# Every third low weight part of the first expert layer made by GpSimd instead of VectorE

**Profile.** The page is one execution under the profiler, slowest core; times in us unless marked ns, Lnnn a source line. Parts: engine busy times, 40 slices in busy tenths (PEclk is TensorE's granted clock), DMA queues, the critical chain, the costliest instruction groups (busy, mean ns, idle before and its releaser), DMA issues.

```text
span 1062.4 us, 23280 instructions
## 1 busy us (share of the span) xinstructions
PE 809.5 (76%) x8466; PEld 604.5 (57%) x8467; DVE 623.8 (59%) x1435; ACT 371.1 (35%) x735; POOL 230.8 (22%) x190
## 2 busy tenths in 40 slices
PE   3978996587898877772877999964310999999993
PEld 2535554543456666661533566644310999999992
DVE  2555774447654555554476588836785556655652
ACT  2214553132231222221221466652513444443440
POOL 2100000000004666653110000000002345445432
PEclk9996997588899999996887699995555999999997
DMA  5990000372341222226497000018616243343334
GB/s 180 130 143 7 2 3 29 133 242 85 109 147 56 79 79 79 79 79 200 71 143 90 2 2 2 3 36 288 237 40 217 56 73 70 68 72 70 68 64 109
DMA packets 78765, 96.76 MB, mean 91 GB/s; under 512 B 14384, under 2 KB 64560, under 8 KB 78672
## 3 DMA queue, kind: packets, MB, share of 16 engines
q1 hardware_dynamic: 64656, 70.69, 27.5%
q0 software_dynamic: 12096, 22.82, 9.4%
q10 hardware_dynamic: 1952, 2.39, 0.7%
HBM read 63.09 MB, written 19.92 MB: 78 GB/s over the span
## 4 chain that ended last, share of the span: by engine, by line
PE 53%; DVE 20%; DMA 9%; issue 7%; another core or an unknown queue 5%; ACT 2%; SPq 2%; DVEq 1%; ACTq 0%; POOLq 0%; POOL 0%
PE bank L757 11%; PE bank L770 10%; PE bank L552 5%; PE bank L573 4%; PE bank L521 3%; PE bank L675 3%; PE bank L666 3%; DVE neg_max L1108 2%; PE bank L482 2%; DMA arena<-in_ctxT 2%; PE bank L669 2%; PE bank L493 2%; DVE arena L1321 2%; PE bank L539 2%
## 5 line engine op out<-in xcount | busy, mean ns | idle before, releaser
L757 PE MATMUL bank<-arena 128*128 128x128 f16 x3024 | 303.8, 220 | 3.3 <-DVE arena L1326 3.3
L770 PE MATMUL bank<-arena 128*128 x1224 | 282.5, 274 | 6.4 <-DVE arena L1334 3.4
L757 PEld LDWEIGHTS bank<-arena 128*128 x3024 | 264.5, 99 | 20.5 <-issue 4.3
L1454 POOL DMA_INDIRECT arena<-xn_d,get_i x87 | 88.9, 1021 | 553.6 <-DVE arena L1321 512.6
L1108 DVE TENSOR_REDUCE neg_max<-bank 128x2 f32<-128x512 f32 (+1 forms) x192 | 125.2, 685 | 29.2 <-PE bank L521 28.3
L770 PEld LDWEIGHTS bank<-arena 128*128 128x128 f16 x1224 | 119.9, 98 | 19.4 <-issue 17.8
L1010 ACT ACTIVATE arena<-bank,arena 128x128 f32<-128x128 f32 x312 | 86.4, 378 | 124.7 <-DMA arena<-in_exp_b 65.3
L893 ACT ACTIVATE arena<-bank 128x1024 f32<-128x1024 f32 x96 | 96.5, 1026 | 11.1 <-PE bank L539 10.8
L1464 POOL DMA_INDIRECT sum_d<-arena,put_i x39 | 64.1, 1644 | 111.8 <-DVE arena L1347 101.6
L742 PE MATMUL bank<-consts,arena 128*128 128x128 f32 x174 | 36.1, 292 | 66.8 <-DVE arena L1321 34.7
L521 PE MATMUL bank<-arena 48*128 48x128 f16 (+1 forms) x512 | 69.2, 270 | 12.1 <-DVE bank L1146 7.6
(11 more groups left out here) (156 smaller groups left out, 1119.9 us busy)
## 6 DMA issues: line engine op xcount, KB each, us to landing
arena<-arena SPq DMA_DIRECT2D x96, 128.0 KB, 6.3
arena<-in_exp_up SPq DMA_DIRECT2D x16, 512.0 KB, 3.9
arena<-in_exp_up SPq DMA_DIRECT2D x5, 1024.0 KB, 7.9
arena<-in_exp_dn SPq DMA_DIRECT2D x5, 1024.0 KB, 7.6
arena<-in_exp_b SPq DMA_DIRECT2D x39, 128.0 KB
arena<-in_ctxT SPq DMA_DIRECT2D x8, 512.0 KB, 7.0
xn_d<-xn_buf SPq DMA_DIRECT2D x8, 512.0 KB, 3.0
arena<-in_exp_dn SPq DMA_DIRECT2D x16, 256.0 KB, 4.2
```

Source lines behind the costliest of these rows:

```text
L757: last = mm(upP[u][:, m // (UB // 2), m % (UB // 2) * P:(m % (UB // 2) + 1) * P], weights(e, 0, w, k * UPW[l] + m * P, P), rowsT[u][x][:, ...
L770: last = mm(yP[u], hidT[u][x][:, k], weights(e, 1, w, k * D, D), start=n == 0, stop=n == n_second - 1)
L1454: pool.indirect_dma_start(rows[i % 2], None, xn_d[l], bass.IndirectOffsetOnAxis(ap=get_i[:, i:i + 1], axis=0)).then_inc(s["rows_in"][i % 2 ...
```

**Old kernel.**

- median of three runs (lowest, highest): 1055.82 us (1053.41, 1058.79)
- profiled execution, its own time: 1064.2 us
- its span in the trace: 1062.4 us
- TensorE matmul busy in the span: 809.5 us, 76%
- VectorE busy: 623.8 us, 59%
- GpSimd busy: 230.8 us, 22%
- line 1321, both layers: 32 operations, 26 of them in a group of 50.6 us, mean 1956 ns
- shared expert, first matmul to first row transpose: 218.72 to 327.22 us

**Computes.**

```python
logits = jnp.einsum('btc,ec->bte', x, router_w)
top_vals, top_idx = jax.lax.top_k(logits, TOP_K)
gates = jax.nn.sigmoid(top_vals)
...
gu = jnp.einsum('nc,ech->neh', xf, gate_up_w)
gate, up = jnp.split(gu, 2, axis=-1)
h = jax.nn.silu(gate) * up
out_all = jnp.einsum('neh,ehc->nec', h, down_w)
moe = jnp.einsum('ne,nec->nc', w_full, out_all).reshape(Bb, Tt, C)
sg = jnp.einsum('btc,sc->bts', x, shared_gate_w)
su = jnp.einsum('btc,sc->bts', x, shared_up_w)
shared = jnp.einsum('bts,cs->btc', jax.nn.silu(sg) * su, shared_down_w)
return moe + shared
```

**Patch.** In the first layer the pieces 2, 5, 8, 11 and 14 are cut by GpSimd: one operation multiplies the staged piece by 64 in place, a second one subtracts the high part and writes f16. These stand in GpSimd's program after the bias adds of line 1441 and before the gathers. All that waited for VectorE's count of low parts waits for both counts.

```diff
             if l == 0:
                 s["hid_v"] = sem("hid_v_0")
+                s["w_lo_pool"], s["w_scaled"] = sem("w_lo_pool_0"), sem("w_scaled_0")
...
+        def cut_done(eng, l, q):
+
+            by_pool = (q + 1) // 3 if l == 0 else 0
+            after(eng, B[l]["w_lo"], q + 1 - by_pool)
+            if by_pool:
+                eng.wait_ge(B[l]["w_lo_pool"], by_pool)
...
                     if q >= 3:
-                        sp.wait_ge(s["w_lo"], q - 2)
+                        cut_done(sp, 0, q - 3)
...
-                pe.wait_ge(s["w_lo"], PIECES)
+                cut_done(pe, l, PIECES - 1)
...
-                    cut_low(0, c * SHB + m)
+                    if (c * SHB + m) % 3 != 2:
+                        cut_low(0, c * SHB + m)
...
+                if l == 0:
+                    for q in range(2, PIECES, 3):
+                        pool.wait_ge(s["w_hi"], q + 1)
+                        high, low = (wts[0][:, ds(q * 2 + part, 1)].rearrange("p o c -> p (o c)") for part in range(2))
+                        pool.tensor_scalar(staged[0][q], staged[0][q], WS, None, ALU.mult).then_inc(s["w_scaled"], 1)
+                        pool.wait_ge(s["w_scaled"], q // 3 + 1)
+                        pool.tensor_tensor(low, staged[0][q], high, ALU.subtract).then_inc(s["w_lo_pool"], 1)
                 S = NS[l]
                 pool.wait_ge(s["xn_kept"], NC * 16)
                 pool.wait_ge(s["routed"], 5)
...
-                pool.wait_ge(s["w_lo"], PIECES if l == 0 else PIECES - 2)
+                cut_done(pool, l, PIECES - 1 if l == 0 else PIECES - 3)
```

**Effect.** Change in run time: +1.8%.

The changed kernel took 1075.43 us, the median of eight runs (1071.27 to 1078.17), against 1056.31 us (1053.41 to 1059.18) for the kernel before: a ratio of 1.0177, 95% interval 1.0151 to 1.0203. It is slower by some 19 us. The profiled execution of after took 1071.08 us, with a span of 1069.2 us; that of before was above all eight of its timings, so the two spans are not subtracted here, but single stages are.

The account below looks back on a forecast made before the run. The prediction took the shared expert to be bound by TensorE's products and, between chunks, VectorE's routing, with the low cuts off the path. Its terms, 0 - 0 + 0, gave 1056.0 us, no measurable change, range 1051 to 1062 us.

Parts of the forecast that it names:

- No gain from the five cuts taken off VectorE: In the shared expert, five cuts of 1.75 us leave VectorE, none on the path, so the gain is about 0.
- GpSimd needs about 7.0 us for a piece, 3.5 us for each operation: First layer's low cuts: estimated by width from 2348 ns for 128x1024, four times VectorE's time for a piece.
- The last piece on GpSimd (14) ends later, but within the slack before the experts: Before the experts: GpSimd ends near 322, first gather about a microsecond later, which fits into the two left.
- The sum "0 - 0 + 0": Whole kernel: no gain from VectorE's cuts and no price from GpSimd's delays, so 1056.0 us.
- its first sentence: In the shared expert, waits run through TensorE and, between chunks, VectorE's routing; the low cuts lie beside.
- The way to slower that the prediction held strongest, 1063 us: GpSimd's two operations take 14 us, rows come 6 us after the residual add, VectorE's routing slows a microsecond or two.

**Why the prediction was wrong.**

The main cause: operations of GpSimd hold VectorE's back, and at two of the five pieces given to GpSimd (a piece is one expert's weights) VectorE was on the path, in the routing that it works out between the chunks of the shared expert. The changed kernel took 1075.43 us instead of 1056.31 (ratio 1.0177, interval 1.0151 to 1.0203). With the same five pieces on GpSimd, but the pieces 5 and 8 moved away from VectorE's routing, the ratio was 1.0013 (0.9983 to 1.0042). With those two pieces alone on GpSimd it was 1.0107 and, in a second timing, 1.0119; with the other three alone 1.0006.

- **No gain from the five cuts taken off VectorE (8.75 us of its time): right.** With all five on GpSimd and no meeting in the routing, the kernel was not faster (1.0013).
- **GpSimd needs about 7.0 us for a piece, 3.5 us for each operation: right in the sum.** Its two operations took 4.08 and 3.09 us where nothing disturbed them, so two errors of half a microsecond cancelled; they took up to 6.03 and 4.25 us where VectorE was there first.
- **The last piece on GpSimd (14) ends later, but within the slack before the experts: right that it costs nothing, too small in the delay.** The first gather of token rows was to begin about a microsecond later. It began 1.73 us before VectorE's last add into the residual, before the change 4.70 us, so it came 3.0 us later; GpSimd needed 8.4 us for that piece, as VectorE's last cut held up its subtraction, and the gather begins 0.9 us behind the piece's end, which the forecast left out. The first matmul of the experts still came 2.51 us behind the first transpose of gathered rows (2.52 before).
- **The sum "0 - 0 + 0" (no gain, no price): this step failed.** The prediction entered GpSimd's work as time of GpSimd alone and left VectorE's routing at its old durations, although its first sentence named the routing as part of the path. In the changed kernel VectorE's time there grew by 3.02, 2.85, 3.01 and 2.77 us in four places, 11.65 us together, and TensorE waited 11.7 us longer for it. The missing term was as large as the whole forecast range, 1051 to 1062 us.
- **The way to slower that the prediction held strongest, 1063 us, had the right mechanism and mis-sized it.** It had VectorE's routing slowed by "a microsecond or two" beside piece 8, and laid the rest on a late last piece. The routing lost 5.8 us at piece 8 and 5.9 us at piece 5, which the prediction did not see at all, and with pieces 2, 11 and 14 on GpSimd, the last one among them, the ratio was 1.0006.

The Trainium skill, "SBUF — State Buffer", section "SBUF: two separate sides", says that VectorE and GpSimd share one pair of ports as an exclusive lock: of a GpSimd operation and a VectorE operation that has two SBUF inputs or runs in a two-port mode, the one that starts first has the pair for its whole instruction, and the other blocks. The trace agrees on both sides: an operation of VectorE over 47 columns took 3.24 us instead of 0.22 behind a scaling by GpSimd, and a scaling by GpSimd that came behind VectorE's one-hot compare took 6.03 us instead of 4.08. In one point the trace differs: the held operation of VectorE ended at 251.28 us, 0.8 us before the recorded end of the scaling (252.08), so not the whole of GpSimd's operation was paid for.

Not all of the 19 us is located. The shared expert grew by 11.0 us in the trace, and by the timings the two pieces in the routing bring 1.1% to 1.2%, some 11 to 13 us. The whole change was 3.6 us above the kernel with those two pieces alone on the same chip, with overlapping intervals; in their traces the shared expert differs by 0.7 us only. A candidate for the rest, not shown, is the attention of the second layer described below.

**What to carry to other kernels.**

Before work is given to GpSimd, mark in the timeline what VectorE does in the stretch where it will run, and whether VectorE is on the path there; in these traces GpSimd's work was free only where VectorE had slack or was waiting (a multiply of VectorE with one input in PSUM was not held: 0.7 us as ever). A hold shows as a longer busy time of the held operation and not as a wait, so look for small operations that take microseconds, and compare one operation's duration across traces. One wait for each of the two pieces, which puts GpSimd's work behind VectorE's critical stretch, gave the loss back here within what can be measured (1.0177 to 1.0013), though it gained nothing either.

**What was not expected of the hardware.**

- The price of a meeting does not depend on how small VectorE's operation is: 47 columns were held 3.0 us, 1536 columns 3.0 us and 3072 columns 2.8 us. It depends on GpSimd's operation: with half its width the time that TensorE waits beyond that of before fell from 11.7 to 4.1 us. The subtraction at half width held VectorE 1.3 us; the scaling held it only 0.6 us of its 2.15 us, and some 3.0 us at full width, so the price is not in proportion to the width.
- GpSimd's scaling with one tensor input was slower (4.08 us for 128x1536 f32) than its subtraction with two (3.09 us for as many columns, with f16 as output).
- The attention of the second layer, far behind the change, takes one of two lengths. From its first score matmul to its last output matmul (both at their begin) it took 143.2 us in the trace of the changed kernel and 138.7 us in that with pieces 5 and 8 alone. The windows of its first 40 us (PE, PEld, DVE, ACT, POOL busy, granted clock, DMA share, GB/s) show how far the clock had risen by then from 0.5, its 1.2 GHz. The changed kernel:

```profile
576.60:616.60 40.00, 34.91 (x326) 18.03 (x330) 26.49 (x46) 13.57 (x16) 0.00 (x0) 0.57 0.28 30
```

With pieces 5 and 8 alone:

```profile
577.20:617.20 40.00, 34.78 (x405) 18.41 (x405) 28.93 (x52) 15.35 (x19) 0.00 (x0) 0.70 0.26 29
```

At nearly the same busy time 326 or 405 matmuls were done in these 40 us, and the stages are 4.5 us apart. In all the traces with the long stage the mean granted clock there was 0.55 to 0.57, in those with the short one 0.70. The length is not bound to the change: the kernel before had the long one in its trace (143.1 us), the kernel with two pieces moved away from the routing, which cost nothing, as well (143.5 us), and the kernel with pieces 2, 11 and 14 on GpSimd the short one (138.7 us). But a second trace of the changed kernel was long again (143.5 us), and one with pieces 5 and 8 alone short again (138.7 us). Each of the three short traces is of the fastest execution of its kernel, which suggests that both lengths occur in one kernel; no kernel was traced with both. It may be a part of the spread of some 10 us between executions of one kernel, and it may hold the 3.6 us left open above. Why the clock is higher there in some traces is not shown.
